# Orders of five engines around the last row tile of a fused attention and expert kernel

## The chip, the cores and the metric

The kernel runs on one core of a Trainium2 chip. The metric is device time in microseconds (us), the median of several runs; lower is better. One execution was also recorded by the hardware profiler. Engines: TensorE (PE: matrix products and transposes), VectorE (DVE), ScalarE (ACT), GpSimd (POOL) and SyncE (SP, which issues most DMA transfers). Each runs its own instruction list in order, and waits on semaphores that the others raise.

## The reference

The input x has 16 x 64 rows of 512 values, 1024 rows in all. Three layers follow each other, each with a layer norm ahead of it and a sum behind it:

1. Cross attention of each batch entry's 64 rows to its own 512 context rows, with a bias `phi` (one [64, 512] matrix per entry, scaled by the betas) added to the scores.
2. Linear attention with 16 heads of 32 values: rotary embedding, `elu + 1` features, one state matrix per batch entry and head, division by the summed keys, output projection.
3. A transformer block: layer norm, q/k/v projection with 16 query and 4 key/value heads, causal softmax attention over the 16 steps for each of the 64 positions, projection, second layer norm, router over 16 experts (two per row, 160 rows at most per expert), and a two-layer GELU network in each expert.

```python
x = x + xattn(layernorm(x), ctx, ctx, phi, phi, phi, Wq, bq, Wk, bk, Wv, bv, betas)
x = x + linear_attn(layernorm(x), W_qkv, W_out)
x = x + block(x, ln1, ln2, qkv_weight, proj_weight, router_weight, moe_w1, moe_w2)
```

## The kernel before

The 1024 rows are `NT` = 8 row tiles of 128. Products that need float32 accuracy are made of three products in a faster format: each operand is split in a high part (`...Hi`, written by ScalarE) and a low part (`...Lo`, the difference, written by VectorE), so every such operand passes both engines.

Each engine has functions for the steps of a tile, with the same names where they belong together:

- `a1` to `a7` (on TensorE from line 433 on): cross attention of one tile. `a7` is its last product; VectorE's `a_out` adds it to x. On GpSimd, `a_bias` scales `phi` and adds a constant per row, `rsqrt("a")` and `rsqrt("b")` are the reciprocal roots of the layer norms (one column each), `a_xb` adds a vector to x.
- `b1` to `b6`: linear attention. `b1` transposes the normalised tile z2, `b2qk` and `b2v` are the q, k and v products, `b3` makes the states, `b4` applies them, `b5` transposes the result, `b6` is the output projection. VectorE does rotary embedding (`b_turn`, `b_rope`), the minimum for the exponential, features (`b_feat`), `b_state`, `b_div`, and the low halves (`b_low`, `b_lin_low`).
- `c1(t)`, `c2(batch, o)`: the block's q/k/v projection. VectorE's `c_norm`, `c_keep` and `c_z` normalise tile t, with two reciprocal roots at once on GpSimd (`rsqrt_both`). `c1` transposes it, ScalarE's `zt` scales it and writes its high part, VectorE's `c_low` its low part. `c2` is 12 products of one 128-column part `o` for a batch of tiles (0 to 3, or 4 to 6), into one of two PSUM banks by turns; ScalarE's `cq` and VectorE's `ckv` empty them. `c2_last` does the same for tile 7 alone in three banks (`psB2`: key and value, `psB0` and `psB1`: query). `weights_c` splits the projection weights, part by part.
- The score stage: `last_heads` spreads the last keys, values and queries; `values` transposes the values of four groups, `scores` makes the scores, VectorE's `scaled` masks them and takes the maximum, GpSimd subtracts it, ScalarE's `exps` takes the exponential, `normalised` divides.

Tiles are worked with an overlap: turn `i` of `body` holds the linear attention of tile i, the cross attention of tile i + 1 and the norm of tile i + 2. Turns 1 to 5 are a hardware loop; turn 0 and turn 6 (`last=True`) are written out, and behind turn 6 each engine has a list of its own for tile 7, the projection and the scores. All orders are written by hand. GpSimd's turn is:

```python
a_bias(i + 1)
first or rsqrt_both(i - 1)
last or (rsqrt("a", i + 2), a_xb(i + 2))
rsqrt("b", i + 1)
```

`a_bias(i + 1)` waits for the `phi` load of that tile, which SP starts once VectorE has read the bias buffer for the tile before. Since the list runs in order, `a_bias` of one turn follows directly on `rsqrt("b")` of the turn before.

Of the kernel before, what the change touches and what calls it, by code (L numbers as in the profile page):

```python
# [16 lines left out]
ALU = mybir.AluOpType  # L17
# [45 lines left out]
def build(nc, x, ctx_nat, ctx_tr, phi, wq, wk, wv, wqkv, wout, wfq, wproj, wrouter, w1, w2, bv, vecs, consts, out):  # L63
    ctx = ExitStack()
    with ctx:
# [249 lines left out]
        def _(sp):  # L315
# [41 lines left out]

            sp.wait_ge(s["b_v"], NT)
            sp.dma_start(WprojT, wproj).then_inc(s["wlate_in"], 16)
            sp.wait_ge(s["c_last"], 2)  # L360
            sp.dma_start(W1[0], w1[0].rearrange("p (k f) -> p k f", k=DK)).then_inc(s["w1_in0"], 16)
            sp.dma_start(W2[0], w2[0].rearrange("p (f h) -> p f h", f=FK)).then_inc(s["w2_in0"], 16)
            sp.wait_ge(s["e_p"], NT)
# [50 lines left out]
        def _(pe):  # L414
# [39 lines left out]
            def a2(n, parts=range(DK)):  # L454
                wait(pe, "a_t1e", n + 1)
                for et in parts:
                    for k in range(DK):
                        last = nc.tensor.matmul(psA0[:, et * P:(et + 1) * P], Mqk[:, k, et * P:(et + 1) * P],  # L458
                                                z1T[:, k * P:(k + 1) * P], start=(k == 0), stop=(k == DK - 1))
                if DK - 1 in parts:  # L460
                    last.then_inc(s["a_q"], 1)
# [28 lines left out]
            def a7(n, first=False):  # L490
                wait(pe, "a_mx", n + 1)
                if first:
                    wait(pe, "a_t6h", 1)
                    for k in range(DK):
                        last = nc.tensor.matmul(psA1, UT[:, k * P:(k + 1) * P], WvT[:, k, :], start=(k == 0), stop=(k == DK - 1))
                else:
                    wait(pe, "a_t6e", n)
                    for k in range(DK):
                        hi, lo = UThi[:, k * P:(k + 1) * P], UTlo[:, k * P:(k + 1) * P]
                        nc.tensor.matmul(psA1, hi, WvHi[:, k, :], start=(k == 0), stop=False)  # L500
                        nc.tensor.matmul(psA1, hi, WvLo[:, k, :], start=False, stop=False)
                        last = nc.tensor.matmul(psA1, lo, WvHi[:, k, :], start=False, stop=(k == DK - 1))
                last.then_inc(s["a_o"], 1)
# [63 lines left out]
            def c1(t):  # L567

                wait(pe, "c_z", t + 1)
                if t == 0:  # L570
                    wait(pe, "a_t6e", NT - 1)
                wait(pe, "c_t1e", t)
                transposes(psTa, z4[t % 2]).then_inc(s["c_t1"], 1)
# [36 lines left out]
            def body(i, first=False, last=False):  # L610

                b1(i)
                if first:
                    pe.wait_ge(s["w_lo"], 3 * DK)
                    pe.wait_ge(s["filled"], 4)
                    pe.wait_ge(s["p_me"], DK + 1)
                else:
                    b6(i - 1)
                b2qk(i), a3(i + 1)
                last or a1(i + 2)  # L620
                b2v_begin(i), a4(i + 1), b2v_end(i), a5(i + 1), b3(i), a6(i + 1)
                if last:
                    c1(0)
                else:
                    a2(i + 2, range(1))
                b4(i)
                if first:
                    pe.wait_ge(s["w_lo"], 4 * DK)
                if last:
                    c1(1)  # L630
                a7(i + 1), b5(i)
                last or a2(i + 2, range(1, DK))
                if first:
                    pe.wait_ge(s["w_lo"], 5 * DK)

# [8 lines left out]
                body(i)  # L644
            body(NT - 2, last=True)
            n = NT - 1
            c1(2), b6(n - 1), b1(n), c1(3)
            b2qk(n), b2v_begin(n), b2v_end(n)
            c2(0, 0), c1(4), c2(0, 1), b3(n), c2(0, 2), c1(5), b4(n), c2(0, 3), b5(n), c1(6), c2(0, 4), b6(n)
            c2(0, 5), c2(1, 0), c1(7), c2(1, 1), c2(1, 2), c2(1, 3), c2(1, 4), c2(1, 5)  # L650
            pe.wait_ge(s["c_lo"], NT)
            pe.wait_ge(s["b_x2"], NT)
            c2_last(psB2, (4, 5)).then_inc(s["c_last"], 1)
            c2_last(psB0, (0, 1))
            c2_last(psB1, (2, 3)).then_inc(s["c_last"], 1)


# [15 lines left out]

            pe.wait_ge(s["wr_in"], 16)
            pe.wait_ge(s["c_qe"], 8)
            pe.wait_ge(s["d_keys"], 2)
            for c in range(CH):
                scores(c)
                if c < 2:
                    values(c)  # L680
            for c in range(2, CH):
                pe.wait_ge(s["d_ve"], c - 1)
                values(c)

            def prob_t(c):
                pe.wait_ge(s["d_prob"], c + 1)
# [158 lines left out]
        def _(act):  # L845
# [130 lines left out]


            def values(c):
                act.wait_ge(s["d_v"], c + 1)
                for o in range(2):  # L980
                    last = nc.scalar.activation(Vrows[:, c, 4 * o:4 * o + 4, :].rearrange("p m d -> p (m d)"),
                                                bank[4 + 2 * (c % 2) + o][:, :], ACT.Copy)
                last.then_inc(s["d_ve"], 1)
# [21 lines left out]
                for j in range(REP):  # L1005
                    copy(WprojHi[:, j, :], WprojT[:, j, :], "w_hi")

            values(0), exps(0), values(1), exps(1), values(2), prob_t(0), exps(2), values(3), prob_t(1), exps(3)
            prob_t(2), rows(0, (0, 1)), weights_late(), prob_t(3), rows(1, (0, 1)), outs(0), outs(1)
            rows(2, (1,)), rows(3, (1,)), outs(2), outs(3)  # L1010

# [45 lines left out]
        def _(pool):  # L1057
# [26 lines left out]
                nc.gpsimd.tensor_tensor(row, row, bvb[:, :], ALU.add).then_inc(s["a_xb"], 1)  # L1084

            def body(i, first=False, last=False):
                a_bias(i + 1)
                first or rsqrt_both(i - 1)
                last or (rsqrt("a", i + 2), a_xb(i + 2))
                rsqrt("b", i + 1)  # L1090

# [52 lines left out]
        def _(dve):  # L1144
# [179 lines left out]
            def last_heads():  # L1324

                dve.wait_ge(s["c_last"], 1)
                halves = psB2.rearrange("p (w h t) -> p w h t", w=2, h=2)
                link(v.tensor_copy(kv_last, halves[:, :, 0]))
                link(v.tensor_tensor(kv_last, halves[:, :, 1], kv_last, ALU.add))
                for w in range(2):  # L1330
                    last = spread_heads((keyB, valB)[w], kv_last[:, w, :], 2)
                last.then_inc(s["d_keys"], 1)
                dve.wait_ge(s["c_last"], 2)
                pairs = [ps.rearrange("p (j h s b) -> p j h s b", j=2, h=2, b=B) for ps in (psB0, psB1)]
                dst = qbuf[:, 0:4096].rearrange("p (b s j) -> p j s b", s=S, j=REP)[:, :, steps(2), :]
                for i in range(2):
                    for j in range(2):
                        last = v.tensor_copy(dst[:, 2 * i + j], pairs[i][:, j, 0])
                link(last)
                for i in range(2):  # L1340
                    for j in range(2):
                        last = v.tensor_tensor(dst[:, 2 * i + j], pairs[i][:, j, 1], dst[:, 2 * i + j], ALU.add)
                last.then_inc(s["d_keys"], 1)

            dve.wait_ge(s["vecs_in"], 16)
# [32 lines left out]
            def body(i, first=False, last=False):  # L1378
                b_low(i)
                first or (b_out(i - 1), c_norm(i - 1))  # L1380
                last or a_norm(i + 2)
                if first:
                    dve.wait_ge(s["a_o"], 1)
                    for k in range(DK):
                        dve.wait_ge(s["w_hi"], 3 * DK + k + 1)
                        v.tensor_tensor(WvLo[:, k, :], WvT[:, k, :], WvHi[:, k, :].bitcast(F32), ALU.subtract
                                        ).then_inc(s["w_lo"], 1)
                first or c_keep(i - 1)
                b_turn(i), a_score(i + 1), b_rope(i), a_rsum(i + 1), b_feat(i)
                last or a_rowc(i + 2)  # L1390
                if last:
                    c_z(0), c_z(1), weights_c(0, 3)
                b_state(i), a_low(i + 1)
                if first:
                    for k in range(DK):
                        dve.wait_ge(s["w_hi"], 4 * DK + k + 1)
                        v.tensor_tensor(WoutLo[:, k, :], Wout[:, k, :], WoutHi[:, k, :].bitcast(F32), ALU.subtract
                                        ).then_inc(s["w_lo"], 1)
                b_div(i)
                if last:  # L1400
                    c_low(0)
                a_out(i + 1), b_norm(i + 1, lin=i)

            body(0, first=True)
# [1 line left out]
                body(i)  # L1406
            body(NT - 2, last=True)
            n = NT - 1
            c_z(2), c_low(1), b_low(n), c_z(3), b_out(n - 1), c_norm(n - 1), c_low(2), weights_c(3, 6), c_keep(n - 1), c_z(4)
            c_low(3), b_turn(n), b_rope(n), c_z(5), b_feat(n), c_low(4), b_state(n), c_z(6), b_div(n)  # L1410
            c_low(5), b_lin_low(n), c_low(6)
            dve.wait_ge(s["a_o"], NT)
            ckv(0, 0), b_out(n), c_norm(n), c_keep(n), c_z(n)
            ckv(0, 1), c_low(n)

            for r in range(NT):
                last = v.tensor_scalar(z3_all[:, r, :], x_all[:, r, :], kept[:, r, 0:1], kept[:, r, 1:2], ALU.subtract, ALU.mult)
# [272 lines left out]
```

## Time and profile before

Three runs took 731.99 us in the median (730.82 to 734.07). The profiled execution took 735.63 us; the span of its records is 733.5 us, with a mean granted TensorE clock of 0.96.

| engine | busy us | share of the span | instructions |
|---|---|---|---|
| TensorE products | 669.5 | 91% | 4111 |
| TensorE weight loads | 519.6 | 71% | 4111 |
| VectorE | 445.3 | 61% | 1043 |
| ScalarE | 290.8 | 40% | 685 |
| GpSimd | 112.4 | 15% | 114 |

| stretch, us | what runs there | TensorE busy us | granted clock |
|---|---|---|---|
| 105 to 140 | loop over row tiles | 34.59 | 1.00 |
| 270 to 285 | turn 6, start of tile 7 | 9.45 | 0.98 |
| 285 to 300 | tile 7 | 12.82 | 0.90 |
| 300 to 315 | tile 7, projection | 13.28 | 1.00 |
| 315 to 330 | projection | 14.48 | 1.00 |
| 424 to 436 | routing | 4.98 | 0.55 |
| 480 to 520 | experts | 40.00 | 1.00 |
| 640 to 680 | experts | 40.00 | 1.00 |

Busy time is the length of an engine's instructions; idle time in brackets behind an instruction is what the engine waited just before it, and the arrow names the instruction that ended the wait. The granted clock is a share of full speed: 1.00 is 2.4 GHz, 0.50 is 1.2 GHz, and a value between means that a stretch has some of both. Products overlap in the array, so an instruction's length is more than its distance to the next.

### The profile page before, as it was taken

What the parts mean: (1) busy time and instruction counts of PE and PEld (TensorE: products, weight loads), DVE (VectorE), ACT (ScalarE), POOL (GpSimd) and SP (SyncE); (2) the same over time, 40 slices, a digit from 0 to 9 for tenths busy, and PEclk for the clock granted to TensorE, in tenths of its full rate; (3) what the DMA queues carried; (4) which work ended last, traced back from release to release, by engine and by line L of the source; (5) the groups of instructions that cost most, each with busy time, mean ns of one, the idle gap of its engine ahead of it and who ended that gap; (6) DMA issues with size and microseconds to landing.
All of it is one profiled execution on the core that took longest, in us unless ns stands there. A gap on an engine that the chain in (4) does not pass through costs nothing.

```text
span 733.5 us, 11466 instructions
## 1 busy us (share of the span) xinstructions
PE 669.5 (91%) x4111; PEld 519.6 (71%) x4111; DVE 445.3 (61%) x1043; ACT 290.8 (40%) x685; POOL 112.4 (15%) x114
## 2 busy tenths in 40 slices
PE   6978999999999996998858858799999999999997
PEld 3826577585666755788747757687888888888885
DVE  0047665556565564656777654687767667777773
ACT  0134313212132244442553314455555556666650
POOL 0021020110201000000204326111111222111110
PEclk9789999999999999999989869899999999999999
DMA  8939935336062400100500364799888788888834
GB/s 301 427 143 375 303 147 229 129 114 225 18 243 89 154 1 1 57 1 14 218 1 1 141 259 165 221 362 300 286 298 298 272 274 281 295 297 294 278 70 179
DMA packets 33048, 142.29 MB, mean 194 GB/s; under 512 B 9732, under 2 KB 11652, under 8 KB 26236
## 3 DMA queue, kind: packets, MB, share of 16 engines
q1 hardware_dynamic: 28860, 132.97, 49.7%
q0 software_dynamic: 4160, 8.94, 5.2%
q8 instruction: 18, 0.29, 0.2%
q14 instruction: 10, 0.08, 0.0%
HBM read 123.16 MB, written 18.95 MB: 194 GB/s over the span
## 4 chain that ended last, share of the span: by engine, by line
PE 57%; issue 21%; DVE 12%; POOL 4%; ACT 3%; DMA 1%; SPq 1%; DVEq 0%; POOLq 0%
PE bank L770 18%; PE bank L789 4%; PE bank L779 4%; PE bank L791 4%; PE bank L790 4%; PE bank L417 3%; PE bank L426 2%; POOL dispatched L1120 2%; POOL rstd L1066 1%; PE bank L515 1%; PE bank L727 1%; PE bank L516 1%; PE bank L517 1%; DVE stats L1149 1%; POOL x_all L1084 1%
## 5 line engine op out<-in xcount | busy, mean ns | idle before, releaser
L770 PE MATMUL bank<-scratch,stream 128*128 128x160 f32 x1024 | 146.0, 304 | 5.6 <-DVE scratch L1548 2.3
L770 PEld LDWEIGHTS bank<-scratch,stream 128*128 128x128 f32 x1024 | 143.3, 192 | 8.7 <-DVE scratch L1548 2.6
L1578 DVE TENSOR_TENSOR w2lo<-stream,w2hi 128x512 fp32r<-128x512 f32 x128 | 87.7, 685 | 38.6 <-ACT w2hi L1023 38.5
L1023 ACT ACTIVATE w2hi<-stream 128x512 fp32r<-128x512 f32 x128 | 77.1, 614 | 0.0
L789 PE MATMUL bank<-w2hi,h1hi 128*128 128x512 f32 x128 | 51.9, 406 | 0.4 <-ACT scratch L1029 0.4
L1132 POOL DMA_INDIRECT acc<-late,tokens x15 | 20.4, 1362 | 200.9 <-DVE late L1566 200.9
L1580 DVE TENSOR_TENSOR h1lo<-scratch,h1hi 128x128 fp32r<-128x128 f32 x128 | 37.4, 292 | 22.5 <-ACT h1hi L1031 22.5
L791 PE MATMUL bank<-w2hi,h1lo 128*128 128x512 f32 x128 | 50.1, 391 | 0.0
L790 PE MATMUL bank<-w2lo,h1hi 128*128 128x512 f32 x128 | 49.8, 389 | 0.0
L1066 POOL TENSOR_TENSOR rstd<-ve,mhalf 128x1 f32<-128x1 f32 x24 | 13.2, 551 | 226.7 <-DVE ve L1155 226.7
L1029 ACT ACTIVATE scratch<-bank 128x160 f32<-128x160 f32 x128 | 37.1, 290 | 24.0 <-PE bank L770 24.0
L847 ACT ACTIVATE stage<-bank 128x512 f32<-128x512 f32 x18 | 10.8, 598 | 89.0 <-PE bank L417 86.8
L515 PE MATMUL bank<-WqkvHi,opThi 128*128 128x512 f32 x96 | 40.0, 417 | 1.8 <-DVE opTlo L1211 1.8
L1566 DVE SCALAR_TENSOR_TENSOR late<-bank,stageB,late 32x512 f32<-32x512 f32 x45 | 33.6, 747 | 12.8 <-ACT late L1044 11.7
L1031 ACT ACTIVATE h1hi<-scratch 128x128 fp32r<-128x128 f32 x128 | 39.6, 310 | 4.1
L1548 DVE TENSOR_SCALAR scratch<-bank,vec 128x128 f32<-128x128 f32 x120 | 33.6, 353 | 8.6 <-PE bank L760 8.1
L516 PE MATMUL bank<-WqkvLo,opThi 128*128 128x512 f32 x96 | 38.5, 401 | 0.0
L517 PE MATMUL bank<-WqkvHi,opTlo 128*128 128x512 f32 x96 | 38.4, 400 | 0.0
L789 PEld LDWEIGHTS bank<-w2hi,h1hi 128*128 128x128 f32 x128 | 24.0, 188 | 17.7 <-issue 12.6
L458 PE MATMUL bank<-stage,scratch 128*128 128x128 f32 x256 | 33.8, 291 | 0.0
L458 PEld LDWEIGHTS bank<-stage,scratch 128*128 128x128 f32 x256 | 32.7, 208 | 0.5 <-issue 0.5
L853 ACT ACTIVATE stageB<-bank,vec 128x128 f32<-128x128 f32 x48 | 18.0, 457 | 37.7 <-PE bank L417 37.7
(237 smaller groups left out, 1239.9 us busy)
## 6 DMA issues: line engine op xcount, KB each, us to landing
stream<-w SPq DMA_DIRECT2D x32, 2048.0 KB, 8.4
stream<-ctx_tr SPq DMA_DIRECT2D x8, 2048.0 KB, 7.7
stream<-ctx_nat SPq DMA_DIRECT2D x8, 2048.0 KB, 7.6
dispatched<-stageB SPq DMA_DIRECT2D x1, 5120.0 KB, 28.8
late<-dispatched SPq DMA_DIRECT2D x15, 256.0 KB
stream<-wqkv SPq DMA_DIRECT2D x1, 3072.0 KB, 23.4
stage<-phi SPq DMA_DIRECT2D x8, 256.0 KB, 7.4
acc<-x_all SPq DMA_DIRECT2D x1, 2048.0 KB, 14.8
```

What stands on the lines that cost most here:

```text
L458: last = nc.tensor.matmul(psA0[:, et * P:(et + 1) * P], Mqk[:, k, et * P:(et + 1) * P], z1T[:, k * P:(k + 1) * P], start=(k == 0), stop=(k ...
L515: nc.tensor.matmul(psB[w], hi, WqkvHi[:, k, c], start=(k == 0), stop=False)
L516: nc.tensor.matmul(psB[w], hi, WqkvLo[:, k, c], start=False, stop=False)
L517: last = nc.tensor.matmul(psB[w], lo, WqkvHi[:, k, c], start=False, stop=(k == DK - 1))
L770: last = nc.tensor.matmul(bank[2 + f % 2][:, 0:CAP], W1[q][:, k, f * P:(f + 1) * P], bufT[q][:, k, :], start=(k == 0), stop=(k == DK - 1))
L789: nc.tensor.matmul(out, h1hi[:, f, :], w2hi[:, f, :], start=(f == 0), stop=False)
L790: nc.tensor.matmul(out, h1hi[:, f, :], w2lo[:, f, :], start=False, stop=False)
L791: last = nc.tensor.matmul(out, h1lo[:, f, :], w2hi[:, f, :], start=False, stop=(f == FK - 1))
L1023: nc.scalar.activation(w2hi[:, f, :], W2[q][:, f, :], ACT.Copy).then_inc(s["m_w2hi"], 1)
L1031: nc.scalar.activation(h1hi[:, f, :], h1T[:, f, 0:P], ACT.Copy).then_inc(s["m_h1hi"], 1)
L1578: v.tensor_tensor(w2lo[:, f, :], W2[q][:, f, :], w2hi[:, f, :].bitcast(F32), ALU.subtract).then_inc(s["m_w2lo"], 1)
L1580: v.tensor_tensor(h1lo[:, f, :], h1T[:, f, 0:P], h1hi[:, f, :].bitcast(F32), ALU.subtract).then_inc(s["m_h1lo"], 1)
```

## The change

Nothing is computed otherwise; orders change, and four pairs of small VectorE instructions are fused.

- GpSimd: `rsqrt_both(i - 1)` now stands ahead of `a_bias(i + 1)` in each turn but the first.
- TensorE, turn 6: `c1(0)` moves behind `b4`, `c1(1)` behind `a7` and `b5`. Tile 7: `c1(2)` moves behind `b6(6)` and `b1(7)`, `c1(3)` behind `b2qk(7)`; `c2(0, 2)` moves ahead of `b3(7)`.
- VectorE: the splits of the projection weights are spread (parts 0, 1 and 2, 3 to 5 instead of 0 to 2, 3 to 5) and moved; `c_keep(6)` ahead of them; `ckv(0, 1)` ahead of `c_keep(7)` and `c_z(7)`.
- Scores: `c2_last` raises its semaphore after each of its three banks, so VectorE takes up the query half from `psB0` while TensorE makes `psB1`, with one copy and one add a bank instead of two and two; `values(1)` runs on the first keys, `values(0)` ahead of all scores, `values(3)` ahead of `values(2)`; ScalarE empties them in that order. SP's load of the first expert's weights waits for the third count.

```diff
@@ -357,7 +357,7 @@
             sp.dma_start(WprojT, wproj).then_inc(s["wlate_in"], 16)
-            sp.wait_ge(s["c_last"], 2)
+            sp.wait_ge(s["c_last"], 3)
             sp.dma_start(W1[0], w1[0].rearrange("p (k f) -> p k f", k=DK)).then_inc(s["w1_in0"], 16)
@@ -619,17 +619,17 @@
                 b2v_begin(i), a4(i + 1), b2v_end(i), a5(i + 1), b3(i), a6(i + 1)
-                if last:
-                    c1(0)
-                else:
-                    a2(i + 2, range(1))
+                last or a2(i + 2, range(1))
                 b4(i)
...
                 if last:
+                    c1(0)
+                a7(i + 1), b5(i)
+                if last:
                     c1(1)
-                a7(i + 1), b5(i)
-                last or a2(i + 2, range(1, DK))
+                else:
+                    a2(i + 2, range(1, DK))
                 if first:
@@ -644,14 +644,13 @@
             n = NT - 1
-            c1(2), b6(n - 1), b1(n), c1(3)
-            b2qk(n), b2v_begin(n), b2v_end(n)
-            c2(0, 0), c1(4), c2(0, 1), b3(n), c2(0, 2), c1(5), b4(n), c2(0, 3), b5(n), c1(6), c2(0, 4), b6(n)
+            b6(n - 1), b1(n), c1(2), b2qk(n), c1(3), b2v_begin(n), b2v_end(n)
+            c2(0, 0), c1(4), c2(0, 1), c2(0, 2), b3(n), c1(5), b4(n), c2(0, 3), b5(n), c1(6), c2(0, 4), b6(n)
             c2(0, 5), c2(1, 0), c1(7), c2(1, 1), c2(1, 2), c2(1, 3), c2(1, 4), c2(1, 5)
...
             c2_last(psB2, (4, 5)).then_inc(s["c_last"], 1)
-            c2_last(psB0, (0, 1))
+            c2_last(psB0, (0, 1)).then_inc(s["c_last"], 1)
             c2_last(psB1, (2, 3)).then_inc(s["c_last"], 1)
@@ -673,14 +672,16 @@
             pe.wait_ge(s["c_qe"], 8)
+            pe.wait_ge(s["d_keys"], 1)
+            values(1)
             pe.wait_ge(s["d_keys"], 2)
+            values(0)
             for c in range(CH):
                 scores(c)
-                if c < 2:
-                    values(c)
-            for c in range(2, CH):
-                pe.wait_ge(s["d_ve"], c - 1)
-                values(c)
+            pe.wait_ge(s["d_ve"], 1)
+            values(3)
+            pe.wait_ge(s["d_ve"], 2)
+            values(2)
 
@@ -976,7 +977,7 @@
             def values(c):
-                act.wait_ge(s["d_v"], c + 1)
+                act.wait_ge(s["d_v"], (2, 1, 4, 3)[c])
                 for o in range(2):
@@ -1005,7 +1006,7 @@
 
-            values(0), exps(0), values(1), exps(1), values(2), prob_t(0), exps(2), values(3), prob_t(1), exps(3)
+            values(1), values(0), exps(0), values(3), exps(1), values(2), prob_t(0), exps(2), prob_t(1), exps(3)
             prob_t(2), rows(0, (0, 1)), weights_late(), prob_t(3), rows(1, (0, 1)), outs(0), outs(1)
@@ -1084,8 +1085,8 @@
             def body(i, first=False, last=False):
+                first or rsqrt_both(i - 1)
                 a_bias(i + 1)
-                first or rsqrt_both(i - 1)
                 last or (rsqrt("a", i + 2), a_xb(i + 2))
@@ -1330,16 +1331,13 @@
                 last.then_inc(s["d_keys"], 1)
-                dve.wait_ge(s["c_last"], 2)
-                pairs = [ps.rearrange("p (j h s b) -> p j h s b", j=2, h=2, b=B) for ps in (psB0, psB1)]
                 dst = qbuf[:, 0:4096].rearrange("p (b s j) -> p j s b", s=S, j=REP)[:, :, steps(2), :]
-                for i in range(2):
-                    for j in range(2):
-                        last = v.tensor_copy(dst[:, 2 * i + j], pairs[i][:, j, 0])
-                link(last)
-                for i in range(2):
-                    for j in range(2):
-                        last = v.tensor_tensor(dst[:, 2 * i + j], pairs[i][:, j, 1], dst[:, 2 * i + j], ALU.add)
+                for i, ps in enumerate((psB0, psB1)):
+                    dve.wait_ge(s["c_last"], 2 + i)
+                    pair = ps.rearrange("p (j h s b) -> p j h s b", j=2, h=2, b=B)
+                    at = dst[:, 2 * i:2 * i + 2]
+                    link(v.tensor_copy(at, pair[:, :, 0]))
+                    last = v.tensor_tensor(at, pair[:, :, 1], at, ALU.add)
                 last.then_inc(s["d_keys"], 1)
@@ -1389,7 +1387,7 @@
                 if last:
-                    c_z(0), c_z(1), weights_c(0, 3)
+                    c_z(0), c_z(1)
                 b_state(i), a_low(i + 1)
@@ -1398,7 +1396,7 @@
                 if last:
-                    c_low(0)
+                    c_low(0), weights_c(0, 1)
                 a_out(i + 1), b_norm(i + 1, lin=i)
@@ -1406,12 +1404,12 @@
             n = NT - 1
-            c_z(2), c_low(1), b_low(n), c_z(3), b_out(n - 1), c_norm(n - 1), c_low(2), weights_c(3, 6), c_keep(n - 1), c_z(4)
-            c_low(3), b_turn(n), b_rope(n), c_z(5), b_feat(n), c_low(4), b_state(n), c_z(6), b_div(n)
+            c_z(2), c_low(1), b_low(n), c_z(3), b_out(n - 1), c_norm(n - 1), c_keep(n - 1), weights_c(1, 3), c_low(2), c_z(4)
+            c_low(3), weights_c(3, 6), b_turn(n), b_rope(n), c_z(5), b_feat(n), c_low(4), b_state(n), c_z(6), b_div(n)
             c_low(5), b_lin_low(n), c_low(6)
             dve.wait_ge(s["a_o"], NT)
-            ckv(0, 0), b_out(n), c_norm(n), c_keep(n), c_z(n)
-            ckv(0, 1), c_low(n)
+            ckv(0, 0), b_out(n), c_norm(n), ckv(0, 1), c_keep(n), c_z(n)
+            c_low(n)
 
```

## Rows read from the trace of the kernel before

**Rows 1.** Waits of TensorE, 60 to 400 us: us in total, times, longest.

```profile
PE bank L417 <- DVE stageB L1159: 3.2, 6, 0.7
```

**Rows 2.** Timeline of GpSimd: start, length, instruction, idle before it and releaser.

```profile
125.45 1.05 POOL L1078 TENSOR_SCALAR stage<-stage,beta,rowc 128x512 f32<-128x512 f32 x1
...
156.26 0.77 POOL L1078 TENSOR_SCALAR stage<-stage,beta,rowc 128x512 f32<-128x512 f32 x1
163.08 0.70 POOL L1070 TENSOR_TENSOR rstd<-ve,mhalf 128x2 f32<-128x2 f32 x1 [6.04 <-DVE ve L1286]
164.49 0.55 POOL L1066 TENSOR_TENSOR rstd<-ve,mhalf 128x1 f32<-128x1 f32 x1 [0.71 <-DVE ve L1155]
...
352.61 1.06 POOL L1107 TENSOR_TENSOR wloop<-wloop,vrow 128x512 f32<-128x512 f32 x1 [25.21 <-DVE vrow L1427]
```

**Rows 3.** Timeline of VectorE in the loop.

```profile
125.47 0.55 DVE L1159 TENSOR_SCALAR stageB<-x_all,mv,rstd 128x512 f32 x1
...
156.30 1.01 DVE L1159 TENSOR_SCALAR stageB<-x_all,mv,rstd 128x512 f32 x1
...
166.43 0.69 DVE L1222 TENSOR_TENSOR scratch<-bank,cst 128x512 f32<-128x512 f32 x1 [0.74 <-PE bank L517]
...
250.22 1.01 DVE L1159 TENSOR_SCALAR stageB<-x_all,mv,rstd 128x512 f32 x1
```

**Rows 4.** Busy time of engines (count), then granted clock, DMA share, GB/s.

```profile
284.00:286.00 2.00, 1.69 (x7) 1.50 (x8) 0.85 (x2) 0.00 (x0) 0.00 (x0) 0.63 0.00 0
286.00:288.00 2.00, 2.00 (x6) 1.56 (x5) 0.00 (x0) 0.00 (x0) 0.00 (x0) 0.51 0.00 0
350.00:352.00 2.00, 2.00 (x26) 1.88 (x23) 0.84 (x2) 0.00 (x0) 0.00 (x0) 0.50 1.03 442
```

**Rows 5.** Timeline of TensorE around the last row tile.

```profile
284.31 0.95 PE L417 MATMUL bank<-cst,stageB 128*128 128x128 f32 x4 [3.26 <-DVE stageB L1297]
...
291.94 0.63 PE L417 MATMUL bank<-cst,stage 128*128 128x128 f32 x4 [2.18 <-ACT stageB L853]
...
300.80 0.40 PE L591 MATMUL bank<-z4hi,WfqHi 128*128 128x512 f32 x1
...
303.56 0.60 PE L417 MATMUL bank<-cst,stageB 128*128 128x128 f32 x4
...
308.63 0.66 PE L417 MATMUL bank<-cst,scratch 128*128 128x128 f32 x4 [1.72 <-DVE scratch L1237]
...
310.31 0.50 PE L591 MATMUL bank<-z4hi,WfqHi 128*128 128x512 f32 x1
...
349.22 1.87 PE L670 MATMUL bank<-stream,qbuf 128*64 128x64 f32 x32 [2.47 <-DVE qbuf L1342]
```

**Rows 6.** Timeline of VectorE around the last row tile and the scores.

```profile
272.70 1.45 DVE L1244 TENSOR_TENSOR kvb<-bank,cst 128x396 f32<-128x396 f32 x4 [0.53 <-PE bank L539]
...
280.65 0.69 DVE L1195 TENSOR_TENSOR x_all<-bank,x_all 128x512 f32<-128x512 f32 x1 [1.99 <-PE bank L502]
...
294.08 1.89 DVE L1310 TENSOR_TENSOR WfqLo<-wloop,WfqHi 128x512 fp32r<-128x512 f32 x3
...
298.20 0.69 DVE L1222 TENSOR_TENSOR scratch<-bank,cst 128x512 f32<-128x512 f32 x1 [1.10 <-PE bank L517]
...
302.11 0.69 DVE L1233 TENSOR_SCALAR scratch<-scratch 128x1024 f32<-128x1024 f32 x1
...
346.79 1.01 DVE L1338 COPY qbuf<-bank 128x128 f32<-128x128 f32 x4 [1.47 <-PE bank L606]
...
354.09 0.69 DVE L1425 SCALAR_TENSOR_TENSOR wloop<-bank,cst 128x512 f32<-128x512 f32 x1 [1.55 <-PE bank L670]
```

**Rows 7.** Timeline of ScalarE around the last row tile.

```profile
304.20 1.51 ACT L853 ACTIVATE stageB<-bank,vec 128x128 f32<-128x128 f32 x4 [9.42 <-PE bank L417]
...
306.27 1.04 ACT L891 ACTIVATE scratch<-scratch 128x1024 f32<-128x1024 f32 x1
...
307.70 1.05 ACT L924 ACTIVATE qbuf<-bank 128x512 f32<-128x512 f32 x1
```

## The prediction

> **What bounds the kernel now.** I read the page's busy shares first, then the waits of TensorE, then the timelines of the engines around each wait. TensorE is busy 91% of the span. In the loop over row tiles it has hardly any gap but one: six waits of at most 0.7 us for the normalised row tile z2 [rows 1]. The timelines of GpSimd and VectorE show what makes that wait long. GpSimd's bias add starts 0.02 to 0.04 us ahead of VectorE's z2. In the row at 125.45 the add takes 1.05 us and z2 0.55; in the row at 156.26 the add takes 0.77 and z2 1.01 [rows 2, 3]. So one of the two is held while the other runs, and from the third turn on it is z2, which TensorE waits for. The turns show the price: from z2 at 125.47 to z2 at 156.30 is 30.83 us, and three turns from 156.30 to 250.22 take 93.92, 31.31 each [rows 3].
>
> Behind the loop the clock is to be read with the waits. It was granted at 0.63 and 0.51 in the two stretches from 284 us [rows 4]; that is 2 x 0.37 / 0.5 + 2 x 0.49 / 0.5 = 3.4 us at 1.2 instead of 2.4 GHz, worth 1.7 us of work. Ahead of it TensorE had waited 3.26 us; a wait of 2.18 us left the clock alone, and after one of 2.47 us, ahead of the scores, it was at 0.50 again [rows 4, 5]. The waits of the last row tile end with VectorE's and ScalarE's products [rows 5], so there the order on those two counts as much as that on TensorE [rows 6, 7]. In the expert stage TensorE is busy without a gap (the stretches of the table), so what is won ahead of it reaches the end.
>
> **The loop: bias behind the pair of reciprocal roots.** The add is the same; it moves from behind `rsqrt("b")` to behind `rsqrt_both`, which ends at 163.08 + 0.70 = 163.78. With 0.77 it ends at 164.55, so `rsqrt("a")`, now at 164.49, comes 0.06 later. That reaches z1 and the copies behind it; VectorE then waits 0.74 us for TensorE anyway [rows 2, 3], and nothing on TensorE is late. z2 is back at 0.55: 0.46 us in each of four turns (156.30 to 250.22), 1.85 us; the two turns before were not hit. Bounds: 0 where the clash only moves, 6 x 0.46 = 2.8 where executions without the profiler are hit in every turn. The phi load that the add waits for is queued on SP by a maximum one turn earlier, and SP's order is untouched there.
> The Trainium skill ("SBUF — State Buffer", Who interferes with whom) says that VectorE and GpSimd share one pair of ports, and that whichever issues first has it for the whole instruction while the other fully blocks. The trace agrees: the add of 156.26 ends at 157.03 and z2 0.28 us behind it. By that rule the new place is safe only while no such VectorE instruction stands beside it; the sum would be the same or, with a new clash, lack the 1.85.
>
> **The last turn (tile 6): `c1` behind `b4`, less weight splitting on VectorE.** I set out from the times of before. `b_state` ends at 272.70 + 1.45 = 274.15 [rows 6]. `b4` may follow at once; I estimate it at 1.1 us (16 products of `b3`, which takes 310.31 - 308.63 = 1.68 with its transposes [rows 5]), to 275.3. `c1(0)`: about 0.4 (0.60, of which the next instruction covers a part), to 275.7. `a7`: 12 products like those of `c2`, 303.56 - 300.80 = 2.76 [rows 5], to 278.5. VectorE meanwhile: `zt(0)` takes 306.27 - 304.20 = 2.07 [rows 7], to 278.0; `c_low` 0.63 and one of the three weight splits (1.89 / 3 = 0.63 [rows 6]), to 279.3. So `a_out(7)` starts at 279.3 instead of 280.65, 1.3 earlier. The two splits taken out of this turn lay in a wait and give nothing themselves.
> Before, TensorE went on at 284.31, 3.66 us behind `a_out`, with `c1(2)`. After, it goes on with `b6(6)`, which needs only the low half of lin: two 0.55 us operations sooner, 2.6 behind `a_out`, 281.9. It was done with `c1(1)` at about 279.5, so a wait of 2.4 us stays. Then `b6` 2.8, `b1` 0.4, and a copy and a subtraction of about 0.6 each with their hand-overs (1.5), beside which `c1(2)` runs: `b2qk(7)` starts at 286.7, needs 24 x 0.23 = 5.6 and ends at 292.3. Before it ended at 291.94 + 0.4 + 5.6 = 297.9. Call this end T: 5.6 earlier if the clock holds, 3.9 with one spell like that of 284 us.
>
> **Tile 7: what is given back.** `c1(3)` now stands behind `b2qk(7)`, and VectorE's `b_turn(7)` is queued behind `c_low(3)` and three weight splits. Before, `b_turn` only waited 1.10 us for TensorE [rows 6]. From T: transposes 0.6, `zt(3)` 2.1, `c_low` 0.6, splits 1.9, so `b_turn` starts at about T + 5.3 instead of T + 0.3. From its start to the end of the minimum 302.11 + 0.69 - 298.20 = 4.6 [rows 6]: T + 9.9. From the exponential to the end of `cq(0, 0)`, which is queued behind it on ScalarE, 307.70 + 1.05 - 306.27 = 2.5 [rows 7]: T + 12.4. TensorE has by then done `c1(3)`, the values, `c2(0, 0)`, `c1(4)` and `c2(0, 1)`, to T + 9.4, and waits 3.0 us, since `c2(0, 2)` needs the bank that `cq(0, 0)` empties. Then `c2(0, 2)` to T + 15.2, `b3` to T + 16.9, `c1(5)`; and `b4` now waits for `b_state` (1.45), which `c2(0, 2)` covered before: `c2(0, 3)` starts at T + 19.6. Before: 310.31 + 2.76 + 0.4 + 1.1 = 314.6, T + 16.7. So 2.9 us are given back. `ckv(0, 1)` ahead of `c_keep` turns one wait of `c2(1, 1)` into one of `c1(7)`: nothing. Net 5.6 - 2.9 = 2.7 with no spell of low clock, 1.0 with one, -0.7 with two. I take one: two waits of 2.4 and 3.0 us stand beside the 2.47 and 3.26 that brought one and the 2.18 that did not [rows 5].
>
> **Scores.** Before, VectorE started the last four copies at 346.79 (1.01 us) and the scores started at 349.22 [rows 5, 6], so copies, adds and hand-over took 2.4. After, the half from `psB0` runs beside TensorE's last products, and behind them stand one fused copy (0.5 at most) and one fused add (0.7 at most): keys ready at 348.0. `values(1)` fills TensorE's wait for it; its wait for the first keys is over by then, so nothing queues behind it for long. `values(0)` costs about 1.1 ahead of the scores, and 32 score products at the upper level take about 1.0 instead of 1.87: first scores at 350.1 instead of 351.1, 1.0 earlier. The second were read at 354.09 after a wait of 1.55 [rows 6]; now they follow the first directly, at 351.6, 2.5 earlier. What follows needs the subtraction on GpSimd (1.06 [rows 2]) and an exponential of about 0.6 behind the first: 353.4 instead of 355.5, 2.1 earlier, and VectorE is busy from there to the last group. I take 2.0, with ends 1.0 and 2.5. `values(3)` and `values(2)` come later on ScalarE too, under VectorE's third group. SP's wait for three instead of two counts ends at the same products.
>
> **Sum.** 1.85 + 1.0 + 2.0 = 4.85 us. The profiled execution took 735.63 (span 733.5), 3.6 above the median of the runs; 4.85 off it is 730.8, and off the median, which I forecast, 727.1.
>
> **The rivals.** (1) Both waits lower the clock: tail -0.7, sum 3.15, 728.8. For it: 3.0 us lies near the 3.26. (2) Neither does: tail 2.7, sum 6.55, 725.4. Against it: 2.47 sufficed once. (3) The clash only moves, to the statistics of z1 or to z1 itself: no loop gain, sum 3.0, 729.0. Against it: beside the new place stand operations of one column and, behind `rsqrt("a")`, z1. The Trainium skill's rule above would make this case if one of them held the ports. (4) Slower: the four waits of about 2.4, 1.5, 3.0 and 1.5 us follow each other so closely that each brings its own spell, and the scores keep theirs: 2.7 - 4 x 1.7 = -4.1 in the tail, 1.1 at the scores, 1.85 in the loop: 1.15 slower, 733.1. It decides once over 6.55 / 0.5 = 13 us are run at 1.2 GHz between 280 and 355 us. Against it: 2.18 and 1.72 us brought none [rows 5].
>
> **How the numbers follow.** Forecast 0.39, (1) 0.25, (2) 0.14, (3) 0.09, (4) 0.08, anything else 0.05. Half a per cent, about what a measurement of this kernel can tell from no change, is 3.7 us. Faster by more: the forecast, (2) and a good third of (1), 0.62. Slower by more: part of (4) and of the unnamed, 0.06. The rest, 0.32, is the same. The range goes from (2) with 1.6 us more, for six clashes without the profiler and the upper end at the scores, to (1) and (3) with the lower end at the scores and a second spell: 723.8 to 731.0.
>
> **What would show it.** Loop: z2 at 0.55 in every turn and turns of 30.8 us. Tail: `b6(6)` behind a wait of some 2.4 us for the low half of lin; `b_turn(7)` 5 us behind `b2qk(7)`; `c2(0, 2)` waiting 3 us for ScalarE's `cq(0, 0)`; granted clock under 1 after one of the two. Scores: no wait of TensorE ahead of them, clock 1.00 at 350 us, second scores read without a wait. I am wrong if the bias add holds another VectorE operation that TensorE needs, if the low half of lin comes as late as before, or if the 4 to 6 us at T are kept in full.

## The result, and the profile after

The changed kernel took 725.15 us in the median of four runs (722.43 to 727.03), the kernel before 731.55 beside it (730.82 to 734.07): a ratio of 0.9908, interval 0.9879 to 0.9937, or 6.7 us (4.6 to 8.9). The forecast was 727.1. The profiled execution took 726.74 us, with a span of 724.5 instead of 733.5. Busy times, from the page of the changed kernel:

```profile
span 724.5 us, 11467 instructions
PE 667.6 (92%) x4111; PEld 518.1 (72%) x4111; DVE 443.6 (61%) x1039; ACT 290.1 (40%) x685; POOL 110.4 (15%) x114
```

The instructions are the same but for VectorE, with 1039 instead of 1043; only their places differ. To see where the 9.0 us of span went I cut both spans at six events of VectorE's timeline and at TensorE's first expert product. The lengths are differences of start or end times there:

| stretch | before | after | gain |
|---|---|---|---|
| start to the first z2 of the hardware loop | 94.57 | 90.13 | 4.44 |
| to the end of the last z2 in the loop | 156.66 | 154.85 | 1.81 |
| to the first copy of the last keys (tail) | 91.88 | 92.56 | -0.68 |
| to the last `normalised` (scores) | 22.08 | 20.25 | 1.83 |
| to the first statistics of a projected row | 19.94 | 20.13 | -0.19 |
| to the slots of the tokens | 44.85 | 44.83 | 0.02 |
| slots to the first expert product | 13.72 | 15.22 | -1.50 |
| experts, to the end | 289.80 | 286.53 | 3.27 |

Lines 2 to 4 of the table hold the edits: 2.96 us. The first is one of chance: no order is changed there, and the same kernel run again needed 87.63. The clock is low there for a time that differs between executions: over the whole stretch it was granted at 0.89 before and at 0.94 in the changed kernel. The last two lines of the table hold no edit either. Two lines on one stretch, busy times with counts of products, weight loads, VectorE, ScalarE and GpSimd, then granted clock; first the kernel before:

```profile
32.00:34.00 2.00, 2.00 (x12) 2.00 (x11) 0.00 (x0) 0.00 (x0) 0.00 (x0) 0.50 1.04 442
```

The same stretch of the changed kernel:

```profile
32.00:34.00 2.00, 2.00 (x9) 1.04 (x8) 0.00 (x0) 1.14 (x4) 0.00 (x0) 1.00 0.94 406
```

**Loop.** VectorE's timeline of the changed kernel, to be held against [rows 3], goes on through the last turn and the scores, [rows 6]:

```profile
121.04 0.55 DVE L1160 TENSOR_SCALAR stageB<-x_all,mv,rstd 128x512 f32 x1
...
151.88 0.55 DVE L1160 TENSOR_SCALAR stageB<-x_all,mv,rstd 128x512 f32 x1
...
244.43 0.55 DVE L1160 TENSOR_SCALAR stageB<-x_all,mv,rstd 128x512 f32 x1
...
273.20 0.68 DVE L1196 TENSOR_TENSOR x_all<-bank,x_all 128x512 f32<-128x512 f32 x1
...
291.38 1.89 DVE L1311 TENSOR_TENSOR WfqLo<-wloop,WfqHi 128x512 fp32r<-128x512 f32 x3
...
293.19 0.68 DVE L1223 TENSOR_TENSOR scratch<-bank,cst 128x512 f32<-128x512 f32 x1
...
341.22 0.61 DVE L1339 COPY qbuf<-bank 128x256 f32<-128x256 f32 x1 [0.26 <-PE bank L606]
341.86 0.62 DVE L1340 TENSOR_TENSOR qbuf<-bank,qbuf 128x256 f32<-128x256 f32 x1
...
344.76 0.69 DVE L1423 SCALAR_TENSOR_TENSOR wloop<-bank,cst 128x512 f32<-128x512 f32 x1 [2.28 <-PE bank L669]
345.48 0.69 DVE L1425 TENSOR_REDUCE vrow<-wloop 128x32 f32<-128x512 f32 x1
346.09 0.68 DVE L1423 SCALAR_TENSOR_TENSOR wloop<-bank,cst 128x512 f32<-128x512 f32 x1
```

z2 takes 0.55 in all turns, and three turns from 151.88 to 244.43 take 92.55, 30.85 each, instead of 93.92. The second scores (346.09) are read with no wait ahead of them; before, that wait was 1.55. GpSimd's add now stands between the two kinds of roots, as its timeline shows, against [rows 2]:

```profile
158.20 0.70 POOL L1071 TENSOR_TENSOR rstd<-ve,mhalf 128x2 f32<-128x2 f32 x1 [6.36 <-DVE ve L1287]
158.89 0.77 POOL L1079 TENSOR_SCALAR stage<-stage,beta,rowc 128x512 f32<-128x512 f32 x1
159.62 0.54 POOL L1067 TENSOR_TENSOR rstd<-ve,mhalf 128x1 f32<-128x1 f32 x1
```

**Tail.** TensorE's timeline of the changed kernel, against [rows 5]:

```profile
275.79 0.50 PE L561 MATMUL bank<-WoutHi,linThi 128*128 128x512 f32 x1 [2.40 <-DVE linTlo L1270]
...
282.25 0.50 PE L515 MATMUL bank<-WqkvHi,opThi 128*128 128x512 f32 x1 [0.98 <-DVE opTlo L1212]
...
300.44 0.47 PE L591 MATMUL bank<-z4hi,WfqHi 128*128 128x512 f32 x1 [2.71 <-ACT qbuf L925]
...
308.20 1.12 PE L548 MATMUL bank<-kvb,stageB 128*64 128x132 f32 x16 [1.06 <-DVE kvb L1245]
...
342.54 1.09 PE L661 MATMUL bank<-cst,stream 128*128 128x128 f32 x8 [0.48 <-DVE qbuf L1340]
```

`b6(6)`, `c2(0, 2)` and `b4(7)` wait 2.40, 2.71 and 1.06 us. Of the first two each was followed by a spell at 1.2 GHz, as the stretches of this kernel show (0.50; a value between is some of both), against [rows 4]:

```profile
276.00:278.00 2.00, 2.00 (x7) 1.54 (x7) 1.41 (x3) 0.00 (x0) 0.00 (x0) 0.73 0.04 8
278.00:280.00 2.00, 2.00 (x6) 1.54 (x5) 0.00 (x0) 0.00 (x0) 0.00 (x0) 0.50 0.00 0
...
300.00:302.00 2.00, 1.56 (x5) 1.26 (x6) 0.73 (x2) 0.29 (x1) 0.00 (x0) 0.70 0.00 0
302.00:304.00 2.00, 2.00 (x6) 1.62 (x5) 0.00 (x0) 0.00 (x0) 0.00 (x0) 0.50 0.00 0
...
342.00:344.00 2.00, 1.52 (x23) 1.30 (x24) 0.48 (x1) 1.42 (x3) 0.00 (x0) 1.00 0.98 246
```

The last of these stretches holds the start of the scores: ahead of them TensorE's longest wait is now 0.48 us instead of 2.47, and they run at 2.4 GHz.

### The profile page after: what moved, and what is told of

It reads as the page before. It is cut to its first block, busy times and chain, and to the rows that moved or that the text cites. A ratio compares the mean times of both kernels' runs of the same rounds, so it can differ in the third digit from the quotient of the medians.

```text
span 724.5 us, 11467 instructions
## 1 busy us (share of the span) xinstructions
PE 667.6 (92%) x4111; PEld 518.1 (72%) x4111; DVE 443.6 (61%) x1039; ACT 290.1 (40%) x685; POOL 110.4 (15%) x114
## 4 chain that ended last, share of the span: by engine, by line
PE 50%; DVE 7%; ACT 2%; issue 2%; POOL 1%; DVEq 0%; POOLq 0%
PE bank L771 20%; PE bank L790 5%; PE bank L780 4%; PE bank L792 4%; PE bank L791 4%; PE bank L417 2%; PE bank L831 2%; PE bank L728 1%; PE bank L591 1%; PE bank L592 1%; PE bank L593 1%; DVE qbuf L1160 1%; ACT attnHi L1002 1%; DVE attnLo L1441 1%; DVE stats L1150 1%
## 5 line engine op out<-in xcount | busy, mean ns | idle before, releaser
L1048 ACT ACTIVATE late<-bank,stageB 128x512 f32<-128x512 f32 x15 | 10.3, 686 | 56.4 <-PE bank L792 56.4
```

## The experiments

### One part at a time

`e1_bias` moves only the bias add:

```diff
-    a_bias(i + 1)
     first or rsqrt_both(i - 1)
+    a_bias(i + 1)
```

> Of the change only the bias add behind the pair of reciprocal roots. Theory (the add holds z2): z2 takes 0.55 us in every turn, turns of 30.8 us, and the kernel gains 1.85 us, up to 2.8 if all six turns were hit without the profiler. Rival (the clash only moves): z1 or its statistics grow from 0.55 to 1.0 us and the gain is 0.

`e2_scores` changes only the score stage: `c2_last` with `psB0` first, copies and adds fused per bank, `values(1)` and `values(0)` ahead of the scores, with ScalarE's order and SP's count to match.

> Of the change only the score stage: the count after each bank, fused copies and adds, values ahead of scores. Theory: second scores read without a wait, granted clock 1.00 ahead of the scores, gain 2.0 us (1.0 to 2.5). Rival (the order of values on ScalarE eats it): exponential of the second group late, gain under 0.5 us.

`e3_tail` changes only the orders of turn 6 and tile 7 on TensorE and VectorE. `e0_after` is the whole change again.

> Of the change only the orders of TensorE and VectorE in the last turn and for tile 7. Theory: what is won up to the end of the q and k products of tile 7 is given back behind it; net between -0.7 and 2.7 us by the spells of low clock, 1.0 with one. Rival (the rest of the 6.4 us that the medians show comes from here): gain over 2.7 us.

> The whole change again, beside its parts on one chip. If the parts add up, its gain is the sum of the three above; theory 3.2 to 6.5 us. Rival: the parts hinder or help each other by more than 1 us.

| kernel | ratio to before | interval | loop | tail | scores | to the first projected statistics |
|---|---|---|---|---|---|---|
| `e1_bias` | 0.9943 | 0.9916 to 0.9970 | 154.86 | 91.63 | 21.95 | 19.87 |
| `e2_scores` | 0.9993 | 0.9976 to 1.0010 | 156.73 | 93.38 | 20.25 | 22.11 |
| `e3_tail` | 0.9998 | 0.9971 to 1.0025 | 156.63 | 91.04 | 22.02 | 21.72 |
| `e0_after` | 0.9926 | 0.9900 to 0.9952 | 154.88 | 92.28 | 20.24 | 20.49 |

The three gains sum to 0.0066, the whole brings 0.0074: the parts add up, within their intervals. Most of it is timed for one moved line of GpSimd. Tails of one order differ, too: 91.88, 91.63 and 93.38 in the kernel before and the first two of these. The difference goes with the clock, which was low for 3.4 us in the first two of these tails and for 6.8 in the third. So a tail from one profile is good to some 1.5 us, unless it is held against one with the same time at low clock, and the timed ratio decides. Alone, the orders of the tail gain nothing that the timing shows (-1.8 to 2.1 us). At 3.4 us of low clock, though, the new order has 91.04 (`e3_tail`) and 90.80 (`f4_fill_scores`, below), and at 6.8 us it has 92.28 (`e0_after`) and 92.56: 0.6 to 1.1 us less than the old order at the same low time. The score stage is about 1.8 us shorter in every kernel with its edit, but in `e2_scores` the stage behind it is 2.17 longer (22.11 against 19.94). `e3_tail`, without that edit, has 21.72 there.

### A clash put back on purpose

`h1_z1` is the whole change with the add behind `rsqrt("a")`, where it meets VectorE's z1:

```diff
     first or rsqrt_both(i - 1)
-    a_bias(i + 1)
-    last or (rsqrt("a", i + 2), a_xb(i + 2))
+    last or rsqrt("a", i + 2)
+    a_bias(i + 1)
+    last or a_xb(i + 2)
```

> The whole change, but the bias add stands behind the reciprocal root of z1, so it starts as z1 does. Theory (one of add and normalisation is held while the other runs): z1 grows from 0.55 to 1.0 us in most turns, z2 stays at 0.55, and since VectorE waits 0.7 us for TensorE behind z1, the turns stay at 30.8 us: same time as the whole change. Rival (the gain came from the pair of roots being earlier, not from the clash): z1 stays at 0.55.

Measured: 0.9935 (0.9908 to 0.9961). GpSimd's timeline of `h1_z1`:

```profile
157.34 0.78 POOL L1079 TENSOR_SCALAR stage<-stage,beta,rowc 128x512 f32<-128x512 f32 x1
```

VectorE's timeline of `h1_z1`:

```profile
157.39 1.01 DVE L1161 TENSOR_SCALAR stage<-x_all,mv,rstd 128x512 f32 x1 [0.66 <-POOL rstd L1067]
...
158.74 0.69 DVE L1224 TENSOR_TENSOR scratch<-bank,cst 128x512 f32<-128x512 f32 x1 [0.27 <-PE bank L517]
```

The add starts 0.05 us ahead, and now z1 takes 1.01. The wait behind it shrinks to 0.27, so VectorE had slack, and the loop is as long as without the clash, 154.89. The Trainium skill ("SBUF — State Buffer", Who interferes with whom) says that the order of issue decides which of the two is blocked; this trace agrees: in all six turns of it the add starts 0.04 to 0.05 us ahead, and z1, the later one, is stretched by 0.46. It ends 0.28 us behind the add, not its own 0.55, so it was held for a part of its length only. What the clash costs depends on who waits for the held engine: before it cost a step of TensorE, here nothing.

### What the low clock costs the tail

`f2_fill` is the whole change with products that nobody reads, written into a bank that is free, in the two long waits:

```diff
+    filler(10, psM)     # matmul(psM, opThi[:, 0:P], WqkvHi[:, 0, 0:D])
     b6(n - 1)
...
-    c2(0, 1), c2(0, 2)
+    c2(0, 1), filler(12, psM), c2(0, 2)
```

> The whole change with products that nothing reads, 10 in TensorE's wait ahead of b6(6) and 12 in that ahead of c2(0, 2), into an unused bank. Theory (low clock follows these waits): granted clock 1.00 from 270 to 310 us, waits that end when they did, 1.7 us gained per spell, 1.7 to 3.4 in all. Rival (the spells come by themselves or cost nothing): clock and time as in the whole change.

Measured: 0.9886 (0.9856 to 0.9916), tail 89.52. TensorE's timeline of `f2_fill`:

```profile
273.40 2.57 PE L638 MATMUL bank<-WqkvHi,opThi 128*128 128x512 f32 x10
276.05 0.50 PE L561 MATMUL bank<-WoutHi,linThi 128*128 128x512 f32 x1
...
296.29 2.96 PE L638 MATMUL bank<-WqkvHi,opThi 128*128 128x512 f32 x12
299.21 0.47 PE L591 MATMUL bank<-z4hi,WfqHi 128*128 128x512 f32 x1
```

The stretches of `f2_fill` that were low in the changed kernel:

```profile
278.00:280.00 2.00, 1.99 (x13) 1.50 (x11) 0.00 (x0) 0.41 (x1) 0.00 (x0) 1.00 0.00 0
...
302.00:304.00 2.00, 2.00 (x24) 1.67 (x23) 0.21 (x1) 1.32 (x2) 0.00 (x0) 1.00 0.00 0
```

With the same order and no spell the tail is 92.56 - 89.52 = 3.0 us shorter. So two spells cost about 3.0, 1.5 each; `f4_fill_scores`, with one spell of 3.4 us in this tail, lies between with 90.80. Without any the tail gains 91.88 - 89.52 = 2.4 on the kernel before, which had one. The Trainium skill ("TensorE: Matmul & The Clock Gate", A second HAM failure mode: psum-queue depth-cycling) says that repeated short idling between groups of products can make the clock fall and return, at a cost in throughput; this tail agrees, with a fall behind each of two waits and 3.0 us lost.

### Taking the waits away

`f1_queue` mends the queues of tile 7. `b_turn` stands ahead of the weight splits, the exponential ahead of `zt(4)`, and `b3` ahead of `c2(0, 2)`:

```diff
 PE  -c2(0, 1), c2(0, 2), b3(n)
     +c2(0, 1), b3(n), c2(0, 2)
 DVE -c_low(3), weights_c(3, 6), b_turn(n), b_rope(n), c_z(5), b_feat(n), c_low(4)
     +b_turn(n), c_low(3), b_rope(n), c_z(5), b_feat(n), weights_c(3, 6), c_low(4)
 ACT -zt(3), zt(4), b2(n), b2v(n)  ...  cq(0, 0), b3(n)
     +zt(3), b2v(n), b2(n)  ...  cq(0, 0), zt(4), b3(n)
```

> The whole change, but for tile 7 VectorE takes the rotary step before the low half that waits for c1(3), and the weight splits behind the features; ScalarE takes the exponential and cq(0, 0) before zt(4); b3 stands ahead of c2(0, 2) again. Theory (what is won at T is given back in these queues): the waits of 2.7 us ahead of c2(0, 2) and 1.06 ahead of the second b4 go, the stretch from the second z2's end to the last keys shrinks by some 4 us, by 1.7 more where a spell of low clock goes with the wait; 3 to 6 us faster than the whole change. Rival (TensorE's low clock alone makes the tail): under 2 us.

`f1b_lin` adds to it that VectorE writes the low half of lin right behind the first statistics, and leaves its first weight split for later.

> As the run before, and in the last turn the low half of lin is taken behind the first statistics of tile 7 and weight split 0 later. Theory: b6(6) starts 1.1 us earlier, its wait falls from 2.4 to about 1.2 us, so the spell of low clock ahead of b1(7) goes too: 1 to 3 us more than the run before. Rival: z2 of tile 7 comes later by as much and the gain is 0.

| kernel | ratio to before | interval | tail |
|---|---|---|---|
| `f1_queue` | 0.9849 | 0.9809 to 0.9888 | 87.02 |
| `f1b_lin` | 0.9834 | 0.9802 to 0.9866 | 84.40 |
| `f1b_again` | 0.9830 | 0.9810 to 0.9851 | 84.43 |

TensorE's timeline of `f1_queue`, where neither instruction waits any more:

```profile
296.35 0.50 PE L591 MATMUL bank<-z4hi,WfqHi 128*128 128x512 f32 x1
...
299.78 1.12 PE L548 MATMUL bank<-kvb,stageB 128*64 128x132 f32 x16
```

One spell is left in `f1_queue`, behind the wait of 2.40 us ahead of `b6(6)`: granted clock 0.57 and 0.58 in the two stretches from 274 us. In `f1b_lin` that wait is down to 1.33, and in the stretches from 268 to 320 us the clock is 1.00 throughout; TensorE's timeline of `f1b_lin`, with the projection's first products:

```profile
272.25 0.50 PE L561 MATMUL bank<-WoutHi,linThi 128*128 128x512 f32 x1 [1.33 <-DVE linTlo L1272]
...
364.06 2.04 PE L728 MATMUL bank<-WprojHi,attnHi 128*128 128x512 f32 x4 [2.31 <-ACT attnHi L1002]
```

The tail is 92.56 - 84.40 = 8.2 us shorter than in the changed kernel. The waits account for 2.71 + 1.06 + (2.40 - 1.33) = 4.8 of it and the two spells for 3.0, which leaves 0.4 unexplained: a wait removed gave its own length and the cost of the spell behind it.

### The spell behind the scores

`f4_fill_scores` is the whole change with transposes that nobody reads in TensorE's waits of the score stage.

> The whole change with transposes that nothing reads in TensorE's waits of the score stage, from the first weighted values to the projection. Theory (what the scores won is lost in part to low clock behind them): clock 1.00 up to the projection, and the stretch from the last probabilities to the first projected row, 20.1 us in the whole change, shrinks by 1 us or more. Rival (ScalarE and VectorE set that stretch): it stays at 20 us.

Measured: 0.9938 (0.9916 to 0.9960), stage 19.56 instead of 20.13: no timed gain, and less in the trace than expected. In `f1b_lin`, though, four projection products take 2.04, at 1.2 GHz. So `f5_fill` puts such transposes into `f1b_lin`, and `f6_fill` more of them into three waits of the routing (18, 34 and 20).

> The version with the queues of tile 7 and the low half of lin mended, again on the chip of the next two. Theory: as before, some 12 us (1.7%) faster than the kernel before; rival: the first measurement was lucky and it is under 1.2%.

> The mended version with transposes that nothing reads in TensorE's waits of the score stage. Theory (a spell that falls on the first projections costs most there): clock 1.00 from the scores to the projection, the stretch from the last probabilities to the first projected row falls from 22.3 to about 19.6 us, 2 to 3 us faster. Rival (ScalarE and VectorE set it): the stretch shrinks by under 1 us.

> As the run before, with such transposes also in the three waits of the routing. Theory: clock 1.00 as the first expert starts, the stretch from the slots to the first expert's products falls from 15.2 to 13.6 us, 1.6 us faster than the run before. Rival: the transposes run at the lower level, overrun the waits and the kernel is slower by 1 us or more.

TensorE's timeline of `f5_fill`:

```profile
364.90 1.17 PE L734 MATMUL bank<-WprojHi,attnHi 128*128 128x512 f32 x4 [0.84 <-ACT attnHi L1008]
```

The four products take 1.17, and the stretch to the first projected statistics is 19.24 instead of 22.25. Timed it is 0.9815 (0.9795 to 0.9834) against 0.9830: intervals that overlap. `f6_fill` took 713.45 us, 0.9770 (0.9745 to 0.9795), the fastest of all. Between the slots and the first expert TensorE makes 64 products. A stretch of them in `f1b_lin`, then all 64 in `f5_fill`:

```profile
420.00:422.00 2.00, 2.00 (x9) 2.00 (x8) 0.00 (x0) 0.00 (x0) 1.47 (x2) 0.50 0.56 217
...
414.89 11.41 PE L837 MATMUL bank<-wloop,qbuf 128*128 128x160 f32 x64 [3.14 <-DVE wloop L1515]
```

The same work in `f6_fill`:

```profile
418.00:420.00 2.00, 2.00 (x17) 2.00 (x16) 0.00 (x0) 0.00 (x0) 1.64 (x2) 1.00 0.66 254
...
414.13 8.96 PE L840 MATMUL bank<-wloop,qbuf 128*128 128x160 f32 x64 [0.92 <-DVE wloop L1518]
```

All 64 now run at 2.4 GHz, and from the slots to the first expert product it is 12.26 instead of the 14.71 of `f5_fill`. Against the kernel before `f6_fill` is 17 us faster.

## Why the prediction was right or wrong

**Loop: right.** Forecast 1.85, measured 1.81, and 1.74 to 1.85 in every kernel with the edit. The gain is that of the clash and not of earlier roots: a turn that the clash spared before took 30.83 us [rows 3], and the turns now take 30.85. TensorE's wait for z2 fell from 3.2 us [rows 1] to 1.2. The fear that the clash only moves (rival 3) was tested: moved to z1, it costs nothing here. The rule of issue order, which the prediction found in the row at 156.26, is not borne out by its row at 125.45: there the add starts 0.02 us ahead as well, and it is the add that is held. Starts so close in the record do not tell which of the two came first.

**The last turn: order right, to a few tenths.** Wait of `b6(6)` 2.40, as forecast. `b2qk(7)` starts at 282.25 and ends, with 5.6, at 287.85: 3.8 earlier than before, counted from the end of the loop; forecast 3.9 with one spell, which stood there.

**Tile 7: giving back right, number of spells wrong.** `b_turn` starts at 293.19, T + 5.3 as forecast. `c2(0, 2)` waits 2.71 (forecast 3.0), `b4` 1.06 (1.45). The step that failed is "I take one": the waits of 2.40 and 2.71 brought one spell each. The tail is 0.68 longer than before, which is rival (1), -0.7, and not +1.0. I had counted spells from three waits of before, of 2.18, 2.47 and 3.26 us. That was too thin, since the same wait brings a spell in one execution and not in another. The wait ahead of `b6(6)` is 2.40 to 2.42 us in six of the kernels; a spell follows in the changed kernel and in `f1_queue`, and none in the other four. TensorE's timeline of `e0_after` has that wait, and the stretch behind it is at full clock:

```profile
273.36 0.50 PE L561 MATMUL bank<-WoutHi,linThi 128*128 128x512 f32 x1 [2.41 <-DVE linTlo L1270]
...
274.00:276.00 2.00, 2.00 (x10) 1.61 (x9) 0.97 (x2) 0.00 (x0) 0.00 (x0) 1.00 0.03 8
```

The wait of 2.18 us of before is there in `e2_scores` too, and here the clock is low behind it:

```profile
285.59 0.63 PE L417 MATMUL bank<-cst,stage 128*128 128x128 f32 x4 [2.17 <-ACT stageB L855]
...
286.00:288.00 2.00, 2.00 (x8) 1.60 (x6) 1.86 (x7) 1.82 (x6) 0.76 (x1) 0.55 0.04 8
```

In `e0_after` the tail is 0.40 longer than before, with one spell, but a long one, from 295.7 to 302.5 us. The forecast +1.0 was for one spell of 3.4 us on either side, and at such equal low time the new order gains 0.6 to 1.1: the order was valued rightly, and the number of spells that went with it was not. `f2_fill` shows 2.4 to be had without any.

**Scores: stage right, worth wrong.** Forecast 2.0, the stage is 1.83 shorter, with no wait over 0.48 us and the clock at 1.00 ahead of the scores. But alone the edit timed at 0.0007, 0.5 us (1.8 at the far end of its interval). The missing step: the stage behind it. In `e2_scores` it is 2.17 longer, and `f5_fill` shows what can lengthen it, the low clock on the first projection products. I had ended the sum at the last `normalised`. Whether the edit brings that low clock is not shown: `e3_tail`, without it, has a stage 1.78 longer, and the changed kernel, with it, one 0.19 longer. The twelve executions of `e2_scores` were granted 0.9645 in the mean and the kernel before 0.9660; 0.0015 of 728 us is 1.1 us, an estimate of what the lower clock took off the 1.8.

**The sum came out near for a reason it did not contain.** The steps forecast give 2.96 in the trace, about rival (1)'s 3.15, and not 4.85; measured were 6.7 and, in the repeat, 5.4 (3.5 to 7.3). That the time lies near the forecast is in part luck. The excess is timed with the moved add: alone it timed at 4.1 us (2.2 to 6.1), more than its loop stage of 1.8. Hits in every turn without the profiler would make 2.8, the upper bound that I had set. The granted clock shows where the rest lies. Of the twelve executions of `e1_bias` seven were granted 0.967 and took 728.57 in the median, 2.2 us less than the nine of the kernel before at 0.967 (730.77). The other five were granted 0.972 to 0.974 and took 723.3 to 726.2; none of the 35 of the kernel before was above 0.969. So at equal clock I estimate the add's worth at about 2.2 us; the rest goes with less time at 1.2 GHz in these five.

The profiles show such times around the first expert. TensorE's 64 products ahead of it, in the changed kernel and in `e0_after`, the same kernel again:

```profile
424.46 11.92 PE L831 MATMUL bank<-wloop,qbuf 128*128 128x160 f32 x64 [3.14 <-DVE wloop L1506]
...
422.05 10.59 PE L831 MATMUL bank<-wloop,qbuf 128*128 128x160 f32 x64 [3.14 <-DVE wloop L1506]
```

That is most of the 1.50 lost in the line of the first expert product; the kernel before had 10.44. In its experts, 3.27 longer, the clock is low from 465.4 to 472.3 us, as one stretch shows:

```profile
470.00:472.00 2.00, 2.00 (x10) 2.00 (x9) 2.00 (x5) 1.29 (x4) 1.37 (x1) 0.50 0.96 363
```

`e1_bias`, with no spell there, has experts of 286.6 us. Why more executions with the moved add get the higher clock stays open.

The trace has one other difference that goes with this edit. GpSimd's timeline of the kernel before, where the slots are written at 429.98:

```profile
433.82 1.33 POOL L1120 DMA_INDIRECT dispatched<-qbuf,scat  x1 [16.09 <-issue]
```

GpSimd's timeline of `e1_bias`, where they are written at 423.89:

```profile
425.05 1.20 POOL L1120 DMA_INDIRECT dispatched<-qbuf,scat  x1 [13.40 <-DVE scat L1501]
```

The first scatter starts 3.7 to 3.8 us behind the slots in the three kernels without the edit and 1.16 in the eleven with it. But the late scatter of `e2_scores` and `e3_tail` reaches neither the first expert product (15.10 and 15.12 behind the slots, 15.22 in the changed kernel) nor the experts' length (286.57 in both), so no profile shows it to cost anything. What makes the scatter late stays open.

One sum of the prediction is off: the upper end of its range, rival (3) with the lower end at the scores and a second spell, is 3.0 - 1.0 - 1.7 = 0.3 us, or 731.7, not 731.0.

## What to carry to other kernels

Before an instruction is moved off a neighbour it clashes with, ask who waits for each of the two: the clash may stay where the held one has slack. Where stages follow each other closely, count the spells of low clock that each new wait can bring as terms of the sum, as a range, since the same wait may bring one or not. Follow a gain through the stage behind the edit, and compare profiles at the same time of low clock: the score stage here won 1.8 us, and in one execution the stage behind it lost 2.2, but another lost 1.8 there without the edit. Taking a wait away paid twice, its length and its spell (8.2 us by three reordered queues); where waits had to stay, products that nobody reads held the clock at 1.00 in this tail.

## What the runs showed of the hardware beyond what I expected

Whether the clock falls behind a wait is not told by the wait's length alone. A wait of 2.40 to 2.42 us of TensorE was followed by a stretch at 1.2 GHz in two profiles of six, and one of 2.17 or 2.18 in one of three; the three waits of 2.46 to 2.47 us ahead of the scores, the five of 2.67 to 2.71 in this tail and the three of 3.26 or 3.27 each went with one. A spell of 3.4 us cost about 1.5 us of this tail. The start of the kernel, with the same code, took 87.27 us with the clock granted at 0.98 and 94.57 at 0.89: one profiled span can lie 7 us off another for that alone.
